# Attention over 16 sequences: projections and stack loads placed earlier in the order of work, value products of a unit in two halves

### What does this kernel compute?

```python
q, k, v = heads(x @ Wq + bq), heads(x @ Wk + bk), heads(x @ Wv + bv)   # 16 heads of 16
scores = einsum('bhid,bhjd->bhij', q, k)
rel = einsum('bhid,pd->bhip', q, rel_key)
bias = take_along_axis(rel, clip(j - i + p - 1, 0, p - 1))
logits = where(j <= i, (scores + bias) * scale, -inf)
out = einsum('bhij,bhjd->bhid', softmax(logits), v)
return out @ Wo + bo
```

### What was edited?

In front of the units the projections of queries and keys of a third sequence are added; within the units the projections of queries and keys are those of sequence n + 3 and come in units 9 and 10 (they were those of n + 2, in units 1 and 2), the values stay at n + 2 and move to unit 2. The evacuations on VectorE and ScalarE and the two ends of the output projection move with them, and the waits on the shared PSUM banks are set to the new order. In the DMA queue `store` and `restack` of sequence n + 2 come before the large `spill` of n + 1, and the small `shift` after `restack`. `pv_in` is issued in two halves, the first ahead of the unit's second fill.

```diff
--- before.py
+++ after.py
@@ -479,13 +479,13 @@
                 restack(0)
                 sp.wait_ge(padded, 16 * 2)
                 for n in range(-1, B - 1):
-                    spill(n + 1, 0)
-                    shift(n + 1, 0)
                     if n + 2 < B:
                         store(n + 2)
-                    spill(n + 1, 1)
+                    spill(n + 1, 0)
                     if n + 2 < B:
                         restack(n + 2)
+                    shift(n + 1, 0)
+                    spill(n + 1, 1)
                     shift(n + 1, 1)
 
             @block.gpsimd
@@ -598,6 +598,8 @@
                 for j in range(1, UNITS, 2):
                     rel_out(0, j)
                 low_x(2)
+                normalise(3)
+                q_out(2)
                 for U, n, u in units():
                     if u == 3 and n > 0:
                         scale(n - 1, 1)
@@ -606,20 +608,20 @@
                     largest(U, n, u)
                     for j in fills(n, u)[1:]:
                         rel_out(n + 1, j)
-                    if u == 0 and 0 < n < B - 2:
-                        low_x(n + 2)
-                    if u == 2 and n < B - 2:
-                        q_out(n + 2)
-                    if u == 5 and n < B - 2:
+                    if u == 3 and n < B - 2:
                         v_out(n + 2)
+                    if u == 5 and n > 0:
+                        low_a(n - 1, 1)
+                    if u == 5 and n < B - 3:
+                        low_x(n + 3)
                     if u == 7 and n > 0:
-                        low_a(n - 1, 1)
-                    if u == 8 and n < B - 3:
-                        normalise(n + 3)
-                    if u == 9 and n > 0:
                         wo_out(n - 1)
-                    if u == 10:
+                    if u == 8 and n < B - 4:
+                        normalise(n + 4)
+                    if u == 9:
                         low_a(n, 0)
+                    if u == 10 and n < B - 3:
+                        q_out(n + 3)
                 scale(B - 1, 1)
                 low_a(B - 1, 1)
                 wo_out(B - 1)
@@ -671,20 +673,21 @@
                 for j in range(0, UNITS, 2):
                     rel_out(0, j)
                 x_out(2)
+                k_out(2)
                 for U, n, u in units():
                     for j in fills(n, u)[:1]:
                         rel_out(n + 1, j)
                     if U >= 2:
                         turned_out(U - 2)
                     exps(U, u)
-                    if u == 2 and n < B - 2:
-                        k_out(n + 2)
-                    if u == 6 and n > 0:
+                    if u == 4 and n > 0:
                         a_out(n - 1, 1)
-                    if u == 9:
+                    if u == 4 and n < B - 3:
+                        x_out(n + 3)
+                    if u == 8:
                         a_out(n, 0)
-                    if u == 11 and n < B - 3:
-                        x_out(n + 3)
+                    if u == 10 and n < B - 3:
+                        k_out(n + 3)
                 turned_out(B * UNITS - 2)
                 turned_out(B * UNITS - 1)
                 a_out(B - 1, 1)
@@ -700,10 +703,7 @@
 
                 def xt_in(m):
                     pe.wait_ge(xn_done, m * 2 + 2)
-                    if m < FRONTS:
-                        since(pe, v_evac, m * 2)
-                    else:
-                        pe.wait_ge(a_low, 2 * (m - FRONTS) + 1)
+                    since(pe, v_evac, m * 2)
                     for k in range(DK):
                         for t in range(2):
                             last = nc.tensor.transpose(F[1][:, k * S + t * ROWS:k * S + (t + 1) * ROWS], xn[0:ROWS, t, k * P:(k + 1) * P], ident[0:ROWS, 0:ROWS])
@@ -719,6 +719,8 @@
 
                 def k_in(m):
                     pe.wait_ge(x_low, m + 1)
+                    if m >= FRONTS:
+                        pe.wait_ge(a_low, 2 * (m - FRONTS) + 1)
                     for g in range(G):
                         last = project(F[1][:, g * S:(g + 1) * S], [((wh[:, k, K, g * P:(g + 1) * P], wl[:, k, K, g * P:(g + 1) * P]), (xh[:, k, :], xl[:, k, :])) for k in range(DK)])
                     last.then_inc(k_mm, 1)
@@ -765,29 +767,34 @@
                             last = nc.tensor.transpose(turned[U % 2][0:S - P, 2 * i + 1, :], prob[U % 3][:, i * RELC + P:i * RELC + S], ident[:, :])
                     last.then_inc(turned_mm, 1)
 
-                def pv_in(U):
+                def pv_in(U, half):
+
                     n, u = divmod(U, UNITS)
                     tile, hs = heads(u)
-                    pe.wait_ge(turned_evac, U + 1)
-                    if u == 0:
-                        pe.wait_ge(v_evac, 2 * (n + 1))
-                        since(pe, normed, 2 * n)
-                    if u == QUADS:
-                        pe.wait_ge(normed, 2 * n + 1)
-                    for i, h in enumerate(hs):
+                    if half == 0:
+                        pe.wait_ge(turned_evac, U + 1)
+                        if u == 0:
+                            pe.wait_ge(v_evac, 2 * (n + 1))
+                            since(pe, normed, 2 * n)
+                        if u == QUADS:
+                            pe.wait_ge(normed, 2 * n + 1)
+                    for i in range(half * len(hs) // 2, (half + 1) * len(hs) // 2):
+                        h = hs[i]
                         out = pv[:, h * VC:h * VC + VW]
                         if tile == 0:
                             last = nc.tensor.matmul(out, pT[U % 2][:, i, :], v1[n % FRONTS][:, 0, h * VC:h * VC + VW], start=True, stop=True)
                         else:
                             nc.tensor.matmul(out, pT[U % 2][:, 2 * i, :], v1[n % FRONTS][:, 0, h * VC:h * VC + VW], start=True, stop=False)
                             last = nc.tensor.matmul(out, pT[U % 2][0:S - P, 2 * i + 1, :], v1[n % FRONTS][0:S - P, 1, h * VC:h * VC + VW], start=False, stop=True)
-                    last.then_inc(pv_mm, 1)
+                    if half == 1:
+                        last.then_inc(pv_mm, 1)
 
                 def o_in(n, t):
 
                     pe.wait_ge(normed, 2 * n + t + 1)
                     if t == 0:
                         pe.wait_ge(v_evac, 2 * min(n + FRONTS, B))
+                        pe.wait_ge(x_low, min(n + FRONTS + 1, B))
                     else:
                         pe.wait_ge(q_lin, G * min(n + FRONTS + 1, B))
                         since(pe, wo_evac, n)
@@ -814,35 +821,41 @@
                 for j in range(UNITS):
                     rel_in(0, j)
                 xt_in(2)
+                q_in(2)
+                k_in(2)
                 for U, n, u in units():
                     scores(U, n, u)
                     for j in fills(n, u)[:1]:
                         rel_in(n + 1, j)
                     if U >= 2:
                         turn(U - 2)
+                    if U >= 3:
+                        pv_in(U - 3, 0)
                     for j in fills(n, u)[1:]:
                         rel_in(n + 1, j)
-                    if u == 1 and n < B - 2:
-                        q_in(n + 2)
                     if u == 2 and n < B - 2:
-                        k_in(n + 2)
-                    if u == 4 and n < B - 2:
                         v_in(n + 2)
+                    if u == 4 and n > 0:
+                        o_in(n - 1, 1)
+                    if u == 4 and n < B - 3:
+                        xt_in(n + 3)
                     if u == 6 and n > 0:
-                        o_in(n - 1, 1)
-                    if u == 8 and n > 0:
                         wo_in(n - 1)
-                    if u == 9:
+                    if u == 8:
                         o_in(n, 0)
-                    if u == 11 and n < B - 3:
-                        xt_in(n + 3)
+                    if u == 9 and n < B - 3:
+                        q_in(n + 3)
+                    if u == 10 and n < B - 3:
+                        k_in(n + 3)
                     if U >= 3:
-                        pv_in(U - 3)
+                        pv_in(U - 3, 1)
                 turn(B * UNITS - 2)
-                pv_in(B * UNITS - 3)
+                pv_in(B * UNITS - 3, 0)
+                pv_in(B * UNITS - 3, 1)
                 turn(B * UNITS - 1)
-                pv_in(B * UNITS - 2)
-                pv_in(B * UNITS - 1)
+                for U in (B * UNITS - 2, B * UNITS - 1):
+                    pv_in(U, 0)
+                    pv_in(U, 1)
                 o_in(B - 1, 1)
                 wo_in(B - 1)
```

### What did one profiled run look like?

One profiled execution on the slowest core, in us unless ns is written; L12 is line 12 of the kernel. 1 busy time (PEld: TensorE's weight loads), 2 busy tenths in 40 slices (PEclk: granted clock), 3 DMA queues, 4 the chain that ended last, 5 costly groups with the idle time before them and its releaser, 6 DMA issues. The chain is left out here.

```text
span 3286.7 us, 53440 instructions
## 1 busy us (share of the span) xinstructions
PE 2992.9 (91%) x17968; PEld 2610.9 (79%) x17968; DVE 1993.9 (61%) x4781; ACT 1105.8 (34%) x1987; POOL 353.9 (11%) x350
## 2 busy tenths in 40 slices
PE   8578888886999986999996899999999999999998
PEld 8467777775888876898985688888888888888887
DVE  7344555555454444777777666676666666676665
ACT  2155666663222212434342222232222222232221
POOL 1111221100000011212222001010000101010100
PEclk9788999997999988999998899999999999999999
DMA  2387778861000006666652100000000000000000
GB/s 54 115 249 248 242 248 263 249 223 57 1 1 0 0 20 147 144 151 145 155 146 60 39 0 26 0 26 0 4 22 0 26 0 26 0 26 0 0 25 25
DMA packets 141727, 259.79 MB, mean 79 GB/s; under 512 B 8607, under 2 KB 101740, under 8 KB 136846
## 3 DMA queue, kind: packets, MB, share of 16 engines
q1 hardware_dynamic: 141614, 258.34, 27.7%
HBM read 143.08 MB, written 115.23 MB: 79 GB/s over the span
## 5 line engine op out<-in xcount | busy, mean ns | idle before, releaser
L1917 PE MATMUL gm_down<-gm_w,gm_hh 128*125 128x512 f32 x2048 | 721.9, 395 | 5.3 <-DVE gm_hl L68 5.3
L1879 ACT ACTIVATE gm_hid<-gm_up,gm_b 128x500 f32<-128x500 f32 x512 | 347.1, 678 | 990.5 <-PE gm_up L1908 937.4
L1918 PE MATMUL gm_down<-gm_w,gm_hl 128*125 128x256 f32 x2048 | 575.2, 281 | 0.0
L1917 PEld LDWEIGHTS gm_down<-gm_w,gm_hh 128*125 128x125 f32 x2048 | 379.5, 185 | 103.2 <-DVE gm_hl L68 9.8
L1908 PE MATMUL gm_up<-gm_xh,gm_w1h 128*128 x1024 | 403.3, 394 | 14.1 <-ACT gm_hid L1879 12.4
L1908 PE MATMUL gm_up<-gm_xl,gm_w1h 128*128 x1024 | 401.4, 392 | 0.0
L1908 PE MATMUL gm_up<-gm_xh,gm_w1l 128*128 x1024 | 399.5, 390 | 0.0
L1918 PEld LDWEIGHTS gm_down<-gm_w,gm_hl 128*125 128x125 f32 x2048 | 381.1, 186 | 2.9
L68 DVE TENSOR_TENSOR gm_hl<-gm_hid,gm_hh 128x500 fp32r<-128x500 f32 x512 | 347.7, 679 | 17.5
L1857 DVE SCALAR_TENSOR_TENSOR H<-gm_down,gm_gate,H 125x256 f32 x256 | 122.0, 481 | 374.4 <-PE gm_down L1918 374.4
L64 DVE CAST gm_hh<-gm_hid 128x500 fp32r<-128x500 f32 x512 | 242.1, 473 | 101.4 <-ACT gm_hid L1879 93.9
(11 more groups left out here) (280 smaller groups left out, 6251.3 us busy)
## 6 DMA issues: line engine op xcount, KB each, us to landing
rel_t<-at_ts SPq DMA_DIRECT2D x16, 2048.0 KB, 10.1
fe_stk<-z_pieces SPq DMA_DIRECT2D x16, 2048.0 KB, 16.1
at_bias<-rel_t SPq DMA_DIRECT2D x16, 2000.0 KB, 11.5
rel_t<-at_ts SPq DMA_DIRECT2D x16, 1024.0 KB, 5.6
at_bias<-rel_t SPq DMA_DIRECT2D x16, 1024.0 KB, 6.1
gm_raw<-in_gm_w SPq DMA_DIRECT2D x16, 1024.0 KB, 5.0
q_pieces<-at_qp SPq DMA_DIRECT2D x96, 128.0 KB, 4.9
k_pieces<-at_kp SPq DMA_DIRECT2D x96, 128.0 KB, 3.3
```

The lines of the kernel that those rows point to most:

```text
L1879: nc.scalar.activation(hid[f % 2][:, :], up[f % 4][:, 0:CHUNK], ACT.Relu, bias=b1[:, ds(e, 1), f:f + 1].rearrange("p a f -> p (a f)")).the ...
L1917: nc.tensor.matmul(down[t][0:ROWS, :], hh[:, f, rows], w2[:, f, :, :].rearrange("p a d -> p (a d)"), start=(f == 0), stop=False)
L1918: last = nc.tensor.matmul(down[t][0:ROWS, 0:D], hl[:, f, rows], w2h[:, f, :], start=False, stop=(f == FT - 1))
```

### What were the times without the change?

| what | us |
|---|---|
| median of 3 runs (lowest to highest) | 3291.32 (3278.99 to 3292.29) |
| the profiled execution's own time | 3288.5 |
| its span | 3286.7 |
| TensorE busy in the span | 2992.9 (91%) |
| VectorE, ScalarE, GpSimd busy | 1993.9, 1105.8, 353.9 |
| large spill, 2048 KB, issue to landing, median | 10.1 |
| large shift, 2000 KB | 11.5 |
| small spill and small shift, 1024 KB each | 5.6, 6.1 |

### What happened to the run time?

Run time went down by 2.3%.

The changed kernel takes 3211.84 us (3207.36 to 3218.78 in 4 runs), the kernel before 3291.54 in the runs beside it: a ratio of 0.9768, 95% interval 0.9739 to 0.9798, so 79.7 us less. The forecast was 3217.

The account below looks back on a forecast made before the run. A loop of fills, spill and stack load was taken to bound the kernel. About 8 us off 38.2 a sequence, limited by DMA to 5.2 (period 33 us), over some 14 sequences gives 73 us: 3217 us, range 3188 to 3250.

Parts of the forecast that it names:

- a loop through the queue sets the period before: Attention stage: fills, spill and stack load wait on each other in a loop; cutting it saves about 4.6 us a sequence.
- the link it named: DMA queue: the stack load is queued behind the previous sequence's 2 MB spill, which waits for all twelve fills.
- TensorE's own pace: Attention stage: about 8 us off the 38.2 us a sequence, a period near 30 us if DMA allowed it.
- 4.6 us of waits: First relative fills on TensorE: standing still until the stack load lands, about 4.6 us a sequence, goes away.
- 2 of slow clock: TensorE after each stand: the granted clock is low for a while; once it holds, an estimated 2 us more is saved.
- up to 1.5 of waits for ScalarE: Second fill on TensorE: its waits for ScalarE, 0.3 us each, are covered by half the value products, up to 1.5 us.
- the DMA engines would not allow it: DMA engines: busy 0.82 of 38.2 us, 31.3 us a sequence with unchanged bytes, so a period of 33 us is expected.
- some gaps: DMA engines: gaps between dependent transfers lift the period from 31.3 us of busy time to an expected 33 us.
- The sum's terms: Whole kernel: 5.2 us less a sequence, over some 14 sequences, gives 73 us.
- the first wait of 17.4 us: Attention stage: first of 15 waits for the stack load, 82.7 us in all; said to belong to the start.
- the two halves of the value products: Second fill on TensorE: half the value products cover its waits for ScalarE, 23.3 us in 77 waits, up to 1.5 us.
- The strongest way to the other side: Fifth unit: small shift queued behind the load, large shift late, a wait as long as the old one returns; about 3290 us.

### Why was the prediction right?

**The main cause.** In the kernel before, a sequence's load of stacked pieces came late for its first relative fills on TensorE, and those fills set off the next load. In one period, and the others are alike: first fill at 398.33 us; small spill at 406.17, as soon as the fourth fill is evacuated; small shift at 411.64, when that spill has landed; behind it the store of the next pieces, issued until 419.95; the load at 423.27, when the store has landed; the next first fill at 436.54, when the load has landed, 38.2 us after the last. The change cuts this loop, and needs both of its halves for it: the store and the load ahead in the queue, and pieces that are ready by then. With the early projections alone the kernel took 3266.82 us and its fills waited for the load as before, 82.7 us in all, because the ready pieces' store stood behind the small spill and shift. With the new queue order alone it took 3272.97, and VectorE waited 90.9 us for shifts, 74.9 of them for the small one, because the queue stood at a store whose pieces were not made. Beside them the kernel before took 3282.03. Alone the parts are worth 15 and 9 us, together 70 beside the same runs and 80 beside the runs of the kernel before that were made with it (3291.54).

**That a loop through the queue sets the period before: right; the link it named was wrong.** The prediction had the load wait for the large spill of 2 MB, and that spill for all twelve fills. The loop is there: the waits of the fills for the load, 82.7 us in 15 before, are absent from the changed kernel's waits, and the period fell from a mean of 37.4 us to 32.9. But the large spill never made the queue wait: each time it went out 0.09 to 0.13 us after the store's last issue, when its fills had been evacuated for 0.2 to 2.1 us. What waited was the store, behind the small spill and shift. The change moves the store ahead of them as well as the load ahead of the large spill, and so the forecast came out with the wrong link in it.

**That TensorE's own pace would be near 30 us a sequence (4.6 us of waits, 2 of slow clock and up to 1.5 of waits for ScalarE off 38.2): right.** With half of the large transfers left out, the period was 29.8 us and the granted clock 1.00, and the large spill waited for the fills again. In the full change the clock came back in part: 0.96 in the mean of the stretches from 190 to 630 us, 0.92 before. The 2 us for it had no working from rows, and no run shows them by themselves.

**That the DMA engines would not allow it, and hold the period at 33 us: right, and this step carried the number.** The floor was worked out from their busy share, 0.82 x 38.2 = 31.3 us, plus some gaps, which were a guess. Measured are 32.9 us at a mean share of 0.95 (0.85 to 0.99 in stretches of 40 us), so 31.3 us busy and 1.6 of gaps; leaving out 2 of some 9 MB a sequence took off 48 us more. The busy time hardly moved with the order of work, 0.82 x 37.4 = 30.7 us a sequence before and 31.3 after, and went with the bytes: with the 2 MB left out it was 0.84 x 29.7 = 24.9. Whether another order of the queue would win some of the gaps back was not tried. The Trainium skill, "Perfetto Trace Analysis", section "Identifying the Most-Contended Engine", says of DMA to go by HBM utilization and not by occupancy, and then to find the DMA resource that binds. The Trainium skill, "DMA: Bandwidth & Descriptors", section "Specifications", gives about 358 GB/s as the HBM limit of a core; the stretches here show 275 to 299 GB/s at a share of 0.95 and more, so by that figure, as an estimate, a sixth or more would have seemed free while the engines were busy. In this kernel the busy share, taken as time a sequence, gave the bound and the byte rate did not.

**The sum's terms: two were off and made up for each other.** The gain of 5.2 us a sequence was read from one period of 38.2 us; the mean was 37.4, and 4.5 us came off, 58.7 over 13 periods and not 73 over 14. Left out was the start: the forecast put the first wait of 17.4 us aside as belonging to it. But the early load takes that wait away too, and the third large spill is issued at 213.93 us instead of 230.51, 16.6 us earlier. Another 6 us came behind the last spill. That the sum came within 5 us of the measured 3211.84 is luck in so far as these errors cancel.

**That the two halves of the value products would cover waits of up to 1.5 us a sequence: the cover was right, the worth was nothing.** With the products in one piece the second fill waited 33.6 us in all instead of 7.4, and the kernel took 3212.66 us, against 3211.84. While the transfers set the pace, what TensorE saves there is not seen in the time.

**The strongest way to the other side: it was there, in small.** The prediction named a large shift that lands late for the fifth unit, with a wait as long as the old one. It does land late: VectorE waits 48.0 us for it in 14 waits, up to 6.3 us (and 10.9 more for the small shift). But that is 3.4 us a sequence, about what the period of 32.9 us has over the 29.8 of TensorE's own pace, and the fills behind VectorE wait 37.1 us in all where they had waited 82.7.

### What carries over to other kernels?

A wait for a load can be a loop through a queue that issues in program order: follow the load back to what stands ahead of it in the queue, and to what that waits for. Do it by the start of each issue: one that follows the issue ahead of it within 0.13 us, as the large spill did here, waited for nothing, however much its code says it must. Moving the load and moving the work that makes its data can be one change: each alone gained under 0.5% here, both over 2%, so that a part gains little alone is no reason to drop it. Before the freed waits are summed, multiply the DMA engines' busy share by the period. Here that gave a floor of 31.3 us, and the new period came to 32.9 until bytes were taken away.

### What did the runs show of the hardware that was not expected?

Several transfers got slower one by one while the kernel got faster. The view of the DMA issues of the whole kernel, before and then after (KB each, median us to landing):

```profile
...
rel_t<-at_ts SPq DMA_DIRECT2D x16, 2048.0 KB, 10.1
...
at_bias<-rel_t SPq DMA_DIRECT2D x16, 2000.0 KB, 11.5
...
```

```profile
...
rel_t<-at_ts SPq DMA_DIRECT2D x16, 2048.0 KB, 14.7
...
at_bias<-rel_t SPq DMA_DIRECT2D x16, 2000.0 KB, 8.4
...
```

In the period read above, the large spill now starts behind the stack load and the small shift, which are both still under way, where the load had started 3 us after it; it takes 14.7 us instead of 10.1. The small spill went from 5.6 to 9.9 us and the small shift from 6.1 to 9.2. The large shift had the stack load beside it and has the store's small pieces now; it takes 8.4 us instead of 11.5. A landing time is read with what is in flight beside it, and none of these says how long the transfer takes alone.
